# Order of the softmax, of the weights' low parts and of the last up products in a gated cross-attention and mixture-of-experts block

### Which function is being tuned?

```python
q, k, v = ln(x) @ Wq + bq, ctx @ Wk + bk, ctx @ Wv + bv
s = q @ k.T / sqrt(128)
s = (s - mean(s)) / (std(s, ddof=1) + 1e-8) + where(mask, -1e-32, 0)
x = x + tanh(g_xattn) * (tile(softmax(s) @ v, 16) @ Wout + bout)

y = ln(x)
scores = sigmoid(y @ router_w.T)                      # 64 experts
sfc = scores + correction_bias
# the 4 of 8 groups with the largest sum of their two best sfc, then the top 8 experts in them
w = scores[top8] / (sum(scores[top8]) + 1e-20) * 2.5
routed = sum over experts e of w[:, e] * relu(y @ up[e])**2 @ down[e]
shared = relu(y @ shared_up)**2 @ shared_down
out = x + tanh(g_ffn) * (routed + shared)
```

### What does the change do?

The softmax on VectorE no longer stands behind the copy of `bias_c`, which moves behind the transposes' copies; ScalarE's second copy of values moves behind the exponentials, and TensorE's second product with `cmat` behind the value products. The three filler products ahead of the transposes of the probabilities go. GpSimd makes two low parts ahead of `rstd2` instead of four; VectorE makes the third, and GpSimd makes three more between `rstd2` and the routing's end, two of them on the routing's steps 12 and 17. `rw_lo` is made before the probabilities are normalised. ScalarE's copies of high parts and its table load come in another order. Up products 14, 15 and 16 stand ahead of down products 5, 6 and 6 instead of 6, 7 and 8.

```diff
@@ -106,14 +106,15 @@
 
 
 AHEAD = 8
-UP_AFTER = {k: AHEAD + k for k in range(NPAIR - AHEAD)}
+UP_AFTER = {0: (8,), 1: (9,), 2: (10,), 3: (11,), 4: (12,), 5: (13, 14), 6: (15, 16)}
 ROUTED_WEIGHTS = 6
 SHARED_WEIGHTS = 2
 SQ_EARLY = 5
 SQ_LEAD = 6
 WARM = 8
-BETWEEN = 3
-UP_LO_EARLY = 4
+BETWEEN = 0
+UP_LO_EARLY = 2
+MAX_STEPS = (12, 17)
 UP_HI_ACT = 6
 LO_LAG = 3
 NG_T = 5
@@ -385,17 +386,22 @@
             pool.wait_ge(s_pn, 2)
             for p in range(UP_LO_EARLY):
                 up_low(pool, p)
+
+            pool.wait_ge(s_v2, 1)
+            pool.tensor_tensor(rstd2[:], v2[:], neg_half[:], ALU.pow).then_inc(s_rstd2, 1)
+            up_low(pool, UP_LO_EARLY + 1)
             rest = slice(UP_PIECES[UP_HI_ACT].start, NU)
             pool.dma_start(up_hi[:, rest, :], up[:, rest, :]).then_inc(l_uphi, 16)
-
-            pool.wait_ge(s_v2, 1)
-            pool.tensor_tensor(rstd2[:], v2[:], neg_half[:], ALU.pow).then_inc(s_rstd2, 1)
-            up_low(pool, UP_LO_EARLY)
             for c, units in enumerate(DN_CHUNKS):
                 pool.dma_start(dn_hi[:, split(units), :], dn[:, units, :]).then_inc(l_dnhi[c], 16)
 
+            for k, steps_done in enumerate(MAX_STEPS):
+
+                pool.wait_ge(s_route, steps_done)
+                up_low(pool, UP_LO_EARLY + 2 + k)
+
             pool.wait_ge(s_g[0], PAIR)
-            for p in range(UP_LO_EARLY + 1, len(UP_PIECES)):
+            for p in range(UP_LO_EARLY + 2 + len(MAX_STEPS), len(UP_PIECES)):
                 up_low(pool, p)
 
             def high(j):
@@ -449,22 +455,24 @@
             act.activation(m2[:, 0:H], m2[:, H:2 * H], ACT.Identity, bias=m_mean[:]).then_inc(s_mc, 1)
             act.copy(rw_hi[:], par("rwT")).then_inc(s_rwhi, 1)
             up_high(0)
-            for i in range(2):
+
+            def values(i):
 
                 act.wait_ge(s_vwp, i + 1)
                 act.copy(vw[:, 2 * i:2 * i + 2, :], vw_ps[i]).then_inc(s_vw, 1)
 
+            values(0)
             for i in range(2):
                 two = slice(2 * i, 2 * i + 2)
                 act.wait_ge(s_z, 2 * (i + 1))
                 act.activation(p_e[:, two, :], z_s[:, two, :], ACT.Exp).then_inc(s_p, 1)
-            up_high(1)
+            values(1)
             act.wait_ge(s_zero, 4)
             for i in range(2):
                 act.wait_ge(s_pTp, i + 1)
                 act.copy(pT[0:SEQ, i, 0, :], pT_ps[i][0:SEQ]).then_inc(s_pT0, 1)
 
-            up_high(2)
+            up_high(1)
             act.wait_ge(s_bias, 1)
             for i in range(2):
                 act.wait_ge(s_x2c, i + 1)
@@ -473,8 +481,9 @@
                 act.wait_ge(s_xlo, i + 1)
                 act.activation(x_sq[:, HALF[i]], x2h_ps[i], ACT.Square, bias=bias_c[:]).then_inc(s_xsq, 1)
 
+            up_high(2)
+            act.preload_act_table_set("sigmoid_and_others")
             up_high(3)
-            act.preload_act_table_set("sigmoid_and_others")
             up_high(4)
             up_high(5)
 
@@ -507,8 +516,8 @@
                     square(done)
                     done += 1
             for k in range(NPAIR):
-                if k in UP_AFTER:
-                    relu(UP_AFTER[k])
+                for j in UP_AFTER.get(k, ()):
+                    relu(j)
                 while done < min(NPAIR, k + SQ_LEAD + 1):
                     square(done)
                     done += 1
@@ -561,8 +570,6 @@
             dve.wait_ge(s_tg, 1)
             dve.wait_ge(s_bop, 1)
             dve.tensor_scalar(bias_o[:], bo_ps, par("bout"), tg[:, 0:1], ALU.add, ALU.mult).then_inc(s_bo, 1)
-            dve.wait_ge(s_bcp, 1)
-            dve.tensor_copy(bias_c[:], bc_ps).then_inc(s_bias, 1)
             dve.wait_ge(s_sigma, 1)
             dve.tensor_scalar(sig_e[:], sigma[:], (SEQ / (SEQ - 1.0)) ** 0.5, SIGMA_EPS * float(H) ** 0.5, ALU.mult,
                               ALU.add).then_inc(s_sige, 1)
@@ -575,6 +582,8 @@
                 dve.scalar_tensor_tensor(out=z_s[:, t, :], in0=z_s[:, t, :], scalar=rz[:, t:t + 1],
                                          in1=mask_t[:, t, :], op0=ALU.mult, op1=ALU.add).then_inc(s_z, 1)
 
+            dve.wait_ge(s_rwhi, 1)
+            dve.tensor_tensor(rw_lo[:], par("rwT"), rw_hi[:].bitcast(F32), ALU.subtract).then_inc(s_rwlo, 1)
             for i in range(2):
                 two = slice(2 * i, 2 * i + 2)
                 dve.wait_ge(s_p, i + 1)
@@ -588,14 +597,15 @@
             for i in range(2):
                 dve.wait_ge(s_pTp, i + 1)
                 dve.tensor_copy(pT[SEQ:P, i, 1, :], pT_ps[i][SEQ:P]).then_inc(s_pT1, 1)
-            dve.wait_ge(s_rwhi, 1)
-            dve.tensor_tensor(rw_lo[:], par("rwT"), rw_hi[:].bitcast(F32), ALU.subtract).then_inc(s_rwlo, 1)
+            dve.wait_ge(s_bcp, 1)
+            dve.tensor_copy(bias_c[:], bc_ps).then_inc(s_bias, 1)
             dve.wait_ge(s_bias, 1)
             for i in range(2):
 
                 dve.wait_ge(s_xhi, i + 1)
                 dve.scalar_tensor_tensor(out=x_lo[:, HALF[i]], in0=x2h_ps[i], scalar=bias_c[:],
                                          in1=x_hi[:, HALF[i]].bitcast(F32), op0=ALU.add, op1=ALU.subtract).then_inc(s_xlo, 1)
+            up_low(dve, UP_LO_EARLY)
             dve.wait_ge(s_ss, 1)
             dve.tensor_scalar(v2[:], ss_ps, 1.0 / H, LN_EPS, ALU.mult, ALU.add).then_inc(s_v2, 1)
             dve.wait_ge(s_lgTp, 1)
@@ -791,8 +801,7 @@
             pe.wait_ge(s_b, 1)
             pe.matmul(m_ps, par("wvT"), par("wout"), start=True, stop=True).then_inc(s_mp, 1)
             pe.matmul(bo_ps, par("wout"), par("bv"), start=True, stop=True).then_inc(s_bop, 1)
-            for i in range(2):
-                pe.matmul(x2h_ps[i], cmat[:], xT[:, HALF[i]], start=True, stop=False)
+            pe.matmul(x2h_ps[0], cmat[:], xT[:, HALF[0]], start=True, stop=False)
 
 
             pe.wait_ge(s_mc, 1)
@@ -803,6 +812,7 @@
                     ins = pe.matmul(vw_ps[i][:, b, :], ctxT_v[:, i, b, :], m2[:], start=True, stop=True)
                 ins.then_inc(s_vwp, 1)
 
+            pe.matmul(x2h_ps[1], cmat[:], xT[:, HALF[1]], start=True, stop=False)
             pe.wait_ge(s_bo, 1)
             pe.matmul(bc_ps, cmat[:], bias_o[:], start=True, stop=True).then_inc(s_bcp, 1)
 
@@ -953,8 +963,8 @@
                 if j == ROUTED_WEIGHTS:
                     routed_weights()
             for j in range(NPAIR):
-                if j in UP_AFTER:
-                    up_product(UP_AFTER[j])
+                for i in UP_AFTER.get(j, ()):
+                    up_product(i)
                 down_product(j)
 
 
```

### What did one profiled run look like?

One profiled execution on the slowest core, in us unless ns is written; L12 is line 12 of the kernel. 1 busy time (PEld: TensorE's weight loads), 2 busy tenths in 40 slices (PEclk: granted clock), 3 DMA queues, 4 the chain that ended last, 5 costly groups with the idle time before them and its releaser, 6 DMA issues.

```text
span 77.3 us, 1094 instructions; the slowest of 8 cores (74.6 to 77.3 us)
## 1 busy us (share of the span) xinstructions
PE 69.8 (90%) x336; PEld 49.7 (64%) x336; DVE 54.9 (71%) x139; ACT 46.4 (60%) x65; POOL 32.4 (42%) x47
## 2 busy tenths in 40 slices
PE   5999899728989999989999999999999999869970
PEld 2365788317758888578466475577887887538740
DVE  2237470697273989999769779966977979999360
ACT  0606381558993999997999948649559693000000
POOL 5102541019999900009999999900221122200000
PEclk9999999999999999999999999999999999999999
DMA  1869989999817469800000725398527628560004
GB/s 19 242 144 285 227 225 286 288 326 314 310 52 183 156 114 328 303 0 0 0 0 4 271 72 208 133 375 307 189 87 269 233 91 322 199 239 0 8 0 136
DMA packets 4614, 13.43 MB, mean 174 GB/s; under 512 B 768, under 2 KB 1280, under 8 KB 4608
## 3 DMA queue, kind: packets, MB, share of 16 engines
q0 software_dynamic: 2160, 7.87, 29.7%
q1 hardware_dynamic: 2016, 5.01, 21.7%
q10 hardware_dynamic: 432, 0.48, 2.3%
HBM read 7.33 MB, written 0.26 MB: 98 GB/s over the span
## 4 chain that ended last, share of the span: by engine, by line
PE 47%; DVE 19%; issue 11%; POOL 9%; DMA 5%; ACT 4%; ACTq 1%; DVEq 0%; POOLq 0%
PE banks L879 11%; POOL up_lo L324 6%; PE banks L847 6%; PE banks L853 6%; PE banks L848 6%; DMA pa_s<-in_pa 5%; PE banks L891 4%; DVE g_lo L629 4%; PE banks L888 3%; PE banks L887 3%; PE banks L870 2%; DVE own L622 2%; POOL rstd L392 1%; PE banks L758 1%; ACT own L490 1%
## 5 line engine op out<-in xcount | busy, mean ns | idle before, releaser
L324 POOL TENSOR_TENSOR up_lo<-up_raw,up_hi 128x512 fp32r<-128x512 f32 (+1 forms) x9 | 10.8, 1222 | 13.2 <-DVE own L620 7.9
L847 PE MATMUL banks<-x_hi,up_hi 128*128 128x512 f32 x34 | 15.6, 459 | 0.0
L622 DVE TENSOR_TENSOR own<-own,banks 128x1024 f32<-128x1024 f32 x11 | 13.2, 1219 | 2.5 <-ACT own L494 2.4
L490 ACT ACTIVATE own<-banks 128x1024 f32<-128x1024 f32 x13 | 13.1, 1027 | 3.0 <-PE banks L853 3.0
L494 ACT ACTIVATE own<-own 128x1024 f32<-128x1024 f32 x13 | 13.3, 1057 | 0.0
L848 PE MATMUL banks<-x_hi,up_lo 128*128 128x512 f32 x34 | 13.3, 391 | 0.0
L853 PE MATMUL banks<-x_lo,up_hi 128*128 128x512 f32 x34 | 13.3, 395 | 0.0
L879 PE MATMUL banks<-own,dn_raw 128*128 128x512 f32 x20 | 9.4, 592 | 0.0
L629 DVE TENSOR_TENSOR g_lo<-own,g_hi 128x1024 fp32r<-128x1024 f32 x7 | 9.1, 1308 | 0.0
L888 PE MATMUL banks<-g_hi,dn_lo 128*128 128x512 f32 x22 | 8.7, 396 | 0.0
L887 PE MATMUL banks<-g_hi,dn_hi 128*128 128x512 f32 x22 | 8.7, 395 | 0.0
(11 more groups left out here) (151 smaller groups left out, 105.2 us busy)
## 6 DMA issues: line engine op xcount, KB each, us to landing
g_hi<-own POOLq DMA_DIRECT2D x7, 512.0 KB, 2.9
g_hi<-up_raw POOLq DMA_DIRECT2D x4, 512.0 KB, 2.9
up_raw<-in_up SPq DMA_DIRECT2D x2, 512.0 KB, 7.7
dn_raw<-in_dn SPq DMA_DIRECT2D x2, 512.0 KB, 11.9
dn_hi<-in_dn POOLq DMA_DIRECT2D x2, 512.0 KB, 5.9
up_raw<-in_up SPq DMA_DIRECT2D x1, 640.0 KB, 10.6
dn_raw<-in_dn SPq DMA_DIRECT2D x1, 640.0 KB, 12.0
up_hi<-in_up POOLq DMA_DIRECT2D x1, 640.0 KB, 4.5
```

The lines of the kernel that those rows point to most:

```text
L324: eng.tensor_tensor(up_lo[:, UP_PIECES[p], :], up_raw[:, UP_PIECES[p], :], up_hi[:, UP_PIECES[p], :].bitcast(F32), ALU.subtract).then_inc( ...
L490: act.activation(act_t[j], h_ps[SLOT_OF[j]], ACT.Relu).then_inc(s_relu, 1)
L622: dve.tensor_tensor(act_t[j], act_t[j], weight.unsqueeze(1).to_broadcast([P, PAIR, NTOK]), ALU.mult).then_inc(s_g[j], PAIR)
L847: pe.matmul(h, up_hi[:, i, :], x_hi[:], start=True, stop=False)
```

### What were the times without the change?

| | before |
|---|---|
| median of 3 runs | 79.31 us (79.14 to 79.38) |
| the profiled execution's own time | 79.12 us |
| its span on the slowest core | 77.3 us (the eight cores: 74.6 to 77.3) |
| TensorE products (PE) busy | 69.8 us, 90% |
| VectorE (DVE) busy | 54.9 us, 71% |
| ScalarE (ACT) busy | 46.4 us, 60% |
| GpSimd (POOL) busy | 32.4 us, 42% |
| chain that ended last | PE 47%, DVE 19%, issue 11%, POOL 9%, DMA 5%, ACT 4% |

### What happened to the run time?

Change in run time: +2.2%.

The changed kernel takes 81.08 us (median of four runs, 80.82 to 81.62), the kernel before 79.34 us (79.14 to 79.51): a ratio of 1.022 (95% interval 1.0185 to 1.026). It is 1.7 us slower; 78.6 us had been forecast, between 77.3 and 79.5.

The account below looks back on a forecast made before the run. The prediction took the softmax to pace the head and TensorE the body, at 2.79 us per up and down product. From 79.3 us it took 1.9 for head and routing and added 1.2 for the end: 78.6 us, between 77.3 and 79.5.

Parts of the forecast that it names:

- The gain of 1.9 us: Head and routing: attention and the up products behind it come 1.9 us sooner, and the routing gains as much.
- The price of the end: End of the body: later squares delay VectorE's last low part, so TensorE's end moves by about 1.2 us.
- The step on the end of the body: Body's end: pair 12's square waits for up product 16; gating 2.7 us later, last low part 1.6, TensorE's end 1.2.
- The step on the head: Head: softmax, freed of VectorE's 2.98 us wait for the bias product, starts 2.3 us sooner; 1.9 us gained for attention.
- The routing step: Routing: earlier reciprocal root lets the sigmoid start 2.3 us earlier; GpSimd's low parts give back 0.4, leaving 1.9 us.
- The fillers: Head, ahead of the probabilities' transposes: filler products cost nothing while TensorE sat idle 1.49 us; removal worth nothing.

### Why was the prediction wrong?

**The main cause.** The two last pairs of up products were moved ahead, and ScalarE's program moved with them: two ReLUs in a row, twice, with the square that VectorE needed next behind both. VectorE stood idle for 2.13 and 1.79 us, later had no gap to make it up in, and the stretch from the routed weights to the end of VectorE's last low part grew from 38.7 to 40.4 us on every core. With nothing but this new order the kernel before took 81.13 us instead of 79.3; with the old order back the changed kernel took 79.14 us; with the same order of products, but a square after each of those ReLUs, 77.62 us.

**The steps that failed.** The sum was 79.3 us, less 1.9 for the head and the routing, plus 1.2 for the end. The gain of 1.9 us failed: the latest core's routed weights came 0.95 us earlier, and what lies outside the spans grew by about as much (2.9 us instead of 1.8 in the two profiled executions). The price of the end was too small: 1.7 us instead of 1.2. The missing 0.95 us, the 1.1 us outside the spans and the 0.5 us at the end are together the 2.5 us between forecast and time.

**The step on the end of the body was right in mechanism and too small.** It said that the gating of pair 12 would come 2.7 us later on the same clock, that twelve operations of VectorE without a gap would follow, and that the last low part would end 1.6 us later. Counted from the routed weights, the gating came at 26.7 us instead of 24.0, the twelve operations took 13.7 us, and the last low part ended 1.7 us later. What failed is the last part of it: that TensorE's end would move by only 1.2 us. Its last group of products began 39.9 us after the routed weights before and 41.6 us after: the full 1.7 us, because it is VectorE's last low part that ends last, and TensorE's work behind that is the same in both.

**The step on the head was read from one kind of core.** The forecast gave the head 1.9 us, because VectorE waited 2.98 us for the bias product and the softmax stood behind it. That wait came from TensorE, whose products with `cmat` and value products took 2.05 and 2.64 us on that core. On half of the cores of the kernel before (the fast kind; the others are the slow kind) they took 1.11 and 1.99 us, and the timeline of one of these shows what was left to win there:

```profile
9.39 1.99 PE L803 MATMUL banks<-m,ctxT_v 128*128 128x256 f32 x8 [0.19 <-ACT m L449]
...
9.93 1.25 POOL L383 TENSOR_TENSOR sigma<-sc_mv,pos_half 128x4 f32<-128x4 f32 x1 [1.56 <-DVE sc_mv L556]
...
11.53 0.16 DVE L565 COPY bias_c<-banks 128x1 f32<-128x1 f32 x1 [1.03 <-PE banks L807]
11.61 0.16 DVE L567 TENSOR_SCALAR sig_e<-sigma 128x4 f32<-128x4 f32 x1
...
13.74 0.33 PE L813 MATMUL banks<-ident,z_s 128*128 128x128 f32 x1 [1.49 <-DVE z_s L585]
```

GpSimd's sigma ends at 11.18 and VectorE reads it at 11.61, so at most 0.4 us was to be had. On a core of the slow kind the softmax did begin 2.5 us sooner, but TensorE, busy with its second product with `cmat` and the bias product until 15.3, came to the transposes only 1.1 us sooner than before; the routed weights came 1.5 us sooner (31.54 instead of 33.05). In the changed kernel the core of the fast kind that kept its clock makes its first transpose at 13.78, against 13.74 here, and its routed weights at 30.2 against 30.4.

**Some of those cores then lose their clock.** The windows view after gives, for stretches of the span, the busy times of TensorE, its weight loads, VectorE, ScalarE and GpSimd, then TensorE's granted clock, the DMA share and GB/s. First a core that kept its clock, then one that did not:

```profile
core 0: us, PE busy (x) PEld busy (x) DVE busy (x) ACT busy (x) POOL busy (x), PEclk, DMA share, GB/s
9.60:14.50 4.90, 2.86 (x13) 2.33 (x13) 3.87 (x23) 2.53 (x7) 1.25 (x1) 1.00 0.88 216
14.50:19.00 4.50, 4.20 (x27) 3.37 (x28) 2.33 (x7) 3.83 (x8) 2.53 (x2) 1.00 0.97 313
```

```profile
core 2: us, PE busy (x) PEld busy (x) DVE busy (x) ACT busy (x) POOL busy (x), PEclk, DMA share, GB/s
9.60:14.50 4.90, 2.87 (x13) 2.34 (x13) 3.90 (x23) 2.52 (x8) 1.25 (x1) 1.00 0.92 258
14.50:19.00 4.50, 4.24 (x17) 3.68 (x18) 1.83 (x6) 3.21 (x9) 2.54 (x2) 0.62 0.99 294
```

After nearly the same work up to 14.5 us, the second core's granted clock is 0.62 on average over the next stretch: most of it at 1.2 GHz. Twelve attention products take 2.69 us there and 1.58 us on the first core. The input of the reciprocal root comes 1.16 us later (20.04 instead of 18.88), the logits 2.09 us later (22.48 instead of 20.39). The other 0.9 us comes with one operation of VectorE on four numbers per partition that falls beside a low part on GpSimd, here on the second core:

```profile
21.25 1.29 POOL L325 TENSOR_TENSOR up_lo<-up_raw,up_hi 128x512 fp32r<-128x512 f32 x1
21.39 1.18 DVE L619 TENSOR_SCALAR rsq_s<-rsq_g 128x4 f32<-128x4 f32 x1
```

It took 0.17 us on the first core, and here ended 0.03 us after the low part. Three of the four cores that lost their clock have it (1.18 to 1.21 us), the two latest among them; before, one core of eight had such a wait. So the routed weights start at 32.1 on the second core instead of 30.2: roughly half of it by the clock and half by this wait. I estimate that without the wait alone the latest core would have been one of the slow kind, at 31.68, and the gain 1.4 us instead of 0.95; no run took it away. Four of eight cores lost their clock in the changed kernel's profile; three did before, where they hid behind the slower kind of core, whose routed weights came at 33.07. So over all cores the latest start of the routed weights moved from 33.07 to 32.12, 0.95 us and not 1.9. The Trainium skill, "TensorE: Matmul & The Clock Gate", section "What's actually happening", says that the point where the clock rises depends on where in a free-running window the first products fall. The profiles agree as far as they go: one program gives cores whose eight value products take 1.99 us and cores where they take 3.78. The clock column reads 1.00 at that time on both kinds, so the rows show the durations and not a rise of the clock.

**The routing step missed part of its cost.** The sigmoid, forecast to start 2.3 us earlier, started 2.1 us earlier on a core of the slow kind (22.36 instead of 24.47) and 1.6 us earlier on the latest core (22.93 instead of 24.49). The forecast gave 0.4 us back for low parts on GpSimd beside the routing. From the sigmoid to the first combined weights the routing took 8.75 us instead of 8.15, 0.6 us more, and 0.8 us went into one copy of 128 x 16 elements, which took 0.96 us instead of 0.17 and ended with GpSimd's low part. With that low part gone the copy took 0.18 us and the kernel 79.91 us instead of 81.08, more than the traces account for. The Trainium skill, "SBUF — State Buffer", section "Who interferes with whom", says that VectorE and GpSimd share a pair of ports, that a copy can need it, and that whichever comes first holds it for its whole instruction. The trace agrees: GpSimd began at 25.52, the copy at 25.88, and they ended 0.03 us apart.

**The fillers** had been called worth nothing. In the trace before they cost nothing, as forecast: TensorE still sat idle for 1.49 us behind them. But with them back the changed kernel took 80.72 us instead of 81.08, and 1.1% over the kernel before instead of 2.2% (intervals 1.0069 to 1.0157 and 1.0185 to 1.026). The slowest core's span, in the median over the executions, was 78.35 us with them and 78.3 without, so the difference lies outside the spans. That their removal is worth nothing is shown for the spans and not for the time.

**What stays open** is why so little of the head's gain reaches the device time. With the head and routing changed and the ups as before, the slowest core's span was 76.4 us, 0.9 us under the 77.3 of before, but the time of that execution was 79.53 us: 3.1 us more than the span, where the profiled executions with the old head show 1.7 to 1.8 us more and those with the new one 2.1 to 3.1. The other executions bear it out. The slowest core's span of that kernel was 76.2 to 76.3 us in the median of ten, against 77.6 to 77.7 before, 1.4 us less, but its time only 0.3 us. In 40 of 41 executions with the old head the time lay 1.7 to 1.9 us above the slowest span, in all 38 with the new one 2.1 to 3.6. No row of these traces shows what lies outside the spans.

### What carries over to other kernels?

When a product is moved ahead on TensorE, look at the program of the engine that drains it: in-order work that comes due earlier must not stand behind the newly moved item. Write the drain's order by when each consumer runs dry, not by copying the producer's. Time small operations of VectorE against the long ones of GpSimd: two of 0.17 us took 0.96 and 1.18 us beside one. And read a head on every core, not on the slowest only: a wait of 3 us on one kind of core was 1 us, with 0.4 us to win, on the other, and the second kind set the time once the first was mended.

### What did the runs show of the hardware?

- One program, one execution: the eight value products took 1.99 us on some cores and 3.78 on others, and the routed weights came between 30.2 and 32.1 us in the changed kernel, between 30.4 and 33.1 before.
- A scalar operation on 4 elements per partition on VectorE took 1.18 us beside one low part on GpSimd, 0.17 us without it.
- A copy of 16 elements per partition on VectorE waited about 0.8 us behind one low part on GpSimd, while the maxima that ran beside the same low part kept their time (three of them in 0.28 us, 0.29 before).
- The device time lay 1.7 to 1.8 us above the slowest span in the three profiled executions with the old head and 2.1 to 3.1 us in the five with the new one; over all executions 1.7 to 1.9 (one 2.5) and 2.1 to 3.6.
